# Rolling out the gather loops, deepening their buffers and re-staging the attention pipeline of a four-layer graph network

### Which function is being tuned?

```python
edge_index = jnp.stack([src, dst])                       # 53125 edges sorted by dst, 3125 nodes of 32 features
h = jnp.maximum(_layernorm(x, axis=-1), 0.0)
x = x + _L0_gnn_ref(h, src, dst, edge_type_20, ...)      # two relational layers, 20 edge types
h = jnp.maximum(_layernorm(x, axis=-1), 0.0)
x = x + _L1_gnn_ref(h, edge_index, 3125)                 # segment_sum(h[src], dst)
h = jnp.maximum(_layernorm(x, axis=-1), 0.0)
x = x + _L2_gnn_ref(h, edge_index, edge_attr_16, ...)    # two edge MLPs, one node MLP
h = jnp.maximum(_layernorm(x, axis=-1), 0.0)
x = x + _L3_gnn_ref(h, Wq, Wk, Wv, Wo, edge_index)       # attention over incoming edges, 4 heads of 8
...
# _L0: W_r = sum_b a[r,b] V[b];  h_v = sum over edges of x[src] @ W_{type} + x @ w_loop + bias, relu between the layers
# _L3:
scores = jnp.einsum('ehd,ehd->eh', q[dst], k[src]) * inv_sqrt_d
m = jax.ops.segment_max(scores, dst, num_segments=N)
e = jnp.exp(scores - m[dst])
denom = jax.ops.segment_sum(e, dst, num_segments=N)
msg = jax.ops.segment_sum(e[:, :, None] * v[src], dst, num_segments=N)
return x + (msg / jnp.maximum(denom, 1e-16)[:, :, None]).reshape(N, 32) @ Wo
```

### What was edited?

The relational passes get 10 buffers, the sum layer 6 and the attention 8 for the gathered rows (and 7, 6, 5 and 3 for its other tiles). Every POOL loop is unrolled, and its DMAs read their indices directly from the index array; DVE's copies and the waits on them are gone. In the sum layer 4 tiles of a group are picked and 7 gathered (3 and 8 before), DVE makes the source one-hot matrix ahead of the destination one, and PE picks for group g before it adds up group g - 1. The attention's last stage stands 5 steps behind its first; the maxima get a PSUM bank of their own, and 3 banks in place of 4 hold scores.

```diff
+GROUPS = T // G
+DEEP = 10
...
+        deep = {"rel1": DEEP, "rel2": DEEP, "att": 8, "sum": 6}
...
-                with pool.Fori(0, ROUNDS) as i:
-                    for b in range(BUFS):
-
-                        pool.wait_ge(indexed, i * BUFS + b + 1)
-                        pool.sem_inc(go, 1)
-                        for t in range(G):
-                            pool.indirect_dma_start(
-                                out=rows[b][:, t, :], out_offset=None, in_=table,
-                                in_offset=bass.IndirectOffsetOnAxis(ap=ibuf[b][:, t:t + 1], axis=0))\
-                                .then_inc(gathered[b], 16)
+                for g in range(GROUPS):
+                    if g >= DEEP:
+                        pool.wait_ge(used, g - DEEP + 1)
+                    for t in range(G):
+                        pool.indirect_dma_start(
+                            out=rows[g % DEEP][:, t, :], out_offset=None, in_=table,
+                            in_offset=bass.IndirectOffsetOnAxis(ap=index[:, g * G + t:g * G + t + 1], axis=0))\
+                            .then_inc(gathered[g % DEEP], 16)
...
-    G, PT, bufs = 11, 3, 4
+    G, PT, bufs = 11, 4, 6
...
@@ sum layer, DVE @@
-                            dve.wait_ge(used, g + 1)
-                            dve.tensor_copy(ibuf[b][:], s["idx_src"][:, bass.ds(g * G, GT)]).then_inc(indexed, 1)
...
+                    for g in range(groups):
+                        b = g % bufs
+                        dve.wait_ge(src_in[b], 16 * (g // bufs + 1))
+                        if g >= 2:
+                            dve.wait_ge(pick_done, g - 1)
+                        for c in range(NB):
+                            last = dve.tensor_scalar(which[g % 2][:, c, :], srcs[b][:], node[:, c:c + 1], None,
+                                                     ALU.is_equal)
+                        last.then_inc(which_ready, 1)
+                        if g >= bufs:
+                            dve.wait_ge(used, g - bufs + 1)
+                        for t in range(G):
+                            here = hot[b][:, t, :] if t < GT else hotb[b][:, t - GT, :]
+                            iota = s["iota"] if t < GT else s["iotab"]
+                            last = dve.tensor_scalar(here, iota[:], s["dstl"][:, g * G + t:g * G + t + 1], None,
+                                                     ALU.is_equal)
+                        last.then_inc(hot_ready, 1)
...
@@ sum layer, PE: add_up(g) waits for the picked and the gathered rows of group g @@
+                    for g in range(groups):
+                        pe.wait_ge(which_ready, g + 1)
+                        if g >= 2:
+                            pe.wait_ge(pick_taken, g - 1)
+                        for t in range(PT):
+                            for c in range(NB):
+                                last = pe.matmul(pp[g % 2][:, t * 3 * F:(t + 1) * 3 * F],
+                                                 which[g % 2][:, c, t * P:(t + 1) * P],
+                                                 top(hpart[:])[:, :, c * F:(c + 1) * F],
+                                                 start=(c == 0), stop=(c == NB - 1))
+                        last.then_inc(pick_done, 1)
+                        if g >= 1:
+                            add_up(g - 1)
+                    add_up(groups - 1)
...
@@ attention @@
-            PR = 4
+            PR = 3
+            DH_, DK, DO, DA, DM = 7, 8, 6, 5, 3
...
+                    for g in range(GROUPS):
+                        if g >= DK:
+                            pool.wait_ge(msg_taken, g - DK + 1)
+                        for t in range(G):
+                            pool.indirect_dma_start(
+                                out=KV[g % DK][:, t, :], out_offset=None, in_=d["kv"],
+                                in_offset=bass.IndirectOffsetOnAxis(ap=s["idx_src"][:, g * G + t:g * G + t + 1], axis=0))\
+                                .then_inc(gathered[g % DK], 16)
...
-                    def step(i, k):
-                        stage(indices, i, k, 0)
-                        stage(maxima, i, k, 2, range(0, G // 2))
-                        stage(gaps, i, k, 3)
-                        stage(onehots, i, k, 0)
-                        stage(messages, i, k, 3)
-                        stage(scores, i, k, 1)
-                        stage(maxima, i, k, 2, range(G // 2, G))
-                        stage(maxima_parts, i, k, 2)
-                    pipeline(dve, ROUNDS, step, 3)
+                    for i in range(GROUPS + LAST_LAG):
+                        stage(messages, i - 5)
+                        stage(maxima, i - 3, range(0, G // 2))
+                        stage(gaps, i - 4)
+                        stage(onehots, i)
+                        stage(maxima, i - 3, range(G // 2, G))
+                        stage(maxima_parts, i - 3)
+                        stage(scores, i - 1)
```

More of the change, by code:

```diff
@@ L151, in build @@
         }
-        s["moved"] = {name: [ctx.enter_context(nc.semaphore(f"{name}_moved{b}")) for b in range(BUFS)]
-                         for name in ("sort", "rel1", "rel2", "sum", "flow", "att")}
+        deep = {"rel1": DEEP, "rel2": DEEP, "att": 8, "sum": 6}
+        s["moved"] = {name: [ctx.enter_context(nc.semaphore(f"{name}_moved{b}")) for b in range(deep.get(name, BUFS))]
+                      for name in ("sort", "rel1", "rel2", "sum", "flow", "att")}
         with ExitStack() as with_records:
@@ L579, in add_up_pass @@
     with ExitStack() as st:
-        rows = [sb(st, f"{name}_rows{b}", [P, G, F]) for b in range(BUFS)]
-        ibuf = [sb(st, f"{name}_index{b}", [P, G], U32) for b in range(BUFS)]
-        hot = [sb(st, f"{name}_onehot{b}", [P, G, P]) for b in range(BUFS)]
+        rows = [sb(st, f"{name}_rows{b}", [P, G, F]) for b in range(DEEP)]
+        hot = [sb(st, f"{name}_onehot{b}", [P, G, P]) for b in range(DEEP)]
         acc = ps(st, f"{name}_acc", [P, 2 * BANK])
         gathered = s["moved"][name]
-        indexed, hot_ready, used, go = (sem(st, f"{name}_{n}") for n in ("indexed", "onehot_ready", "used", "waits"))
+        hot_ready, used = (sem(st, f"{name}_{n}") for n in ("onehot_ready", "used"))
         parts = init(st, acc)
@@ L589, in _ @@
             def _(pool):
-                with pool.Fori(0, ROUNDS) as i:
-                    for b in range(BUFS):
-                        pool.wait_ge(indexed, i * BUFS + b + 1)
-                        pool.sem_inc(go, 1)
-                        for t in range(G):
-                            pool.indirect_dma_start(
-                                out=rows[b][:, t, :], out_offset=None, in_=table,
-                                in_offset=bass.IndirectOffsetOnAxis(ap=ibuf[b][:, t:t + 1], axis=0))\
-                                .then_inc(gathered[b], 16)
+                for g in range(GROUPS):
[6 more added lines that the diff above has]
+                            .then_inc(gathered[g % DEEP], 16)
             @block.vector
             def _(dve):
-                for i in range(ROUNDS):
-                    for b in range(BUFS):
-                        g = i * BUFS + b
-                        dve.wait_ge(used, g + 1)
[L607 to L611, removed]
+                for g in range(GROUPS):
+                    if g >= DEEP:
+                        dve.wait_ge(used, g - DEEP + 1)
+                    for t in range(G):
+                        last = dve.tensor_scalar(hot[g % DEEP][:, t, :], s["iota"][:],
+                                                 s["dstl"][:, g * G + t:g * G + t + 1], None, ALU.is_equal)
+                    last.then_inc(hot_ready, 1)
                 if "dve" in parts:
@@ L616, in _ @@
             def _(pe):
-                pe.sem_inc(used, BUFS)
                 parts["pe"](pe)
                 regs = [pe.alloc_register(f"{name}_col{t}") for t in range(G)]
[L620 to L630, removed]
+                for g in range(GROUPS):
+                    pe.load(regs, s["dcol"][0:1, 0, g * G:(g + 1) * G])
+                    pe.wait_ge(hot_ready, g + 1)
+                    pe.wait_ge(gathered[g % DEEP], 16 * G * (g // DEEP + 1))
+                    for t in range(G):
+                        col = pe.snap(regs[t], min_val=0, max_val=(NB - 1) * F)
+                        last = pe.matmul(acc[:, bass.ds(col, F)], hot[g % DEEP][:, t, :], rows[g % DEEP][:, t, :],
+                                         start=False, stop=True, skip_group_check=True)
+                    last.then_inc(used, 1)
             if "sp" in parts:
@@ L714, in sum_layer @@
 def sum_layer(nc, a, s, d, sb, ps, sem, more):
-    G, PT, bufs = 11, 3, 4
-    rounds = T // G // bufs
-    assert rounds * bufs * G == T
+    G, PT, bufs = 11, 4, 6
+    groups = T // G
+    assert groups * G == T
     GT = G - PT
@@ L782, in sum_layer @@
             src_in = [sem(st2, f"sum_sources_in{b}") for b in range(bufs)]
```

(102 more changed lines are left out.)

237 lines of the change are left out of this document (92 added, 145 removed).

### What does the profiler show before the change?

The page is one execution under the profiler, slowest core; times in us unless marked ns, Lnnn a source line. Parts: engine busy times, 40 slices in busy tenths (PEclk is TensorE's granted clock), DMA queues, the critical chain, the costliest instruction groups (busy, mean ns, idle before and its releaser), DMA issues. The chain is left out here.

```text
span 4015.7 us, 58705 instructions
## 1 busy us (share of the span) xinstructions
PE 2205.6 (55%) x20301; PEld 1703.8 (42%) x20301; DVE 1905.4 (47%) x6164; ACT 476.9 (12%) x1072; POOL 2606.4 (65%) x2544
## 2 busy tenths in 40 slices
PE   0500000233333733333367777999999987878871
PEld 0300000233333533333366674666666655666651
DVE  8200000111112211111477775777777756999987
ACT  0100000000000100000000002222222212333320
POOL 3777777577777277777577774555555527777750
PEclk9555555555555555555577767999999987888885
DMA  4301110100001200000211110000000001111120
GB/s 90 90 7 7 8 7 7 55 14 13 13 14 13 86 13 13 14 13 14 21 22 22 22 20 12 11 10 11 10 10 10 11 4 29 28 28 28 28 22 4
DMA packets 122959, 85.86 MB, mean 21 GB/s; under 512 B 75092, under 2 KB 109016, under 8 KB 122456
## 3 DMA queue, kind: packets, MB, share of 16 engines
q0 software_dynamic: 80160, 46.17, 9.4%
q1 hardware_dynamic: 42552, 36.17, 3.1%
HBM read 54.41 MB, written 27.29 MB: 20 GB/s over the span
## 5 line engine op out<-in xcount | busy, mean ns | idle before, releaser
L596 POOL DMA_INDIRECT rel_rows<-message_table,rel_index x880 | 837.7, 952 | 365.1 <-issue 267.6
L628 PE MATMUL rel_acc<-rel_rows,rel_onehot 128*128 128x32 f32 x1760 | 398.0, 402 | 705.5 <-DMA rel_rows<-message_table,rel_index 705.5
L1000 POOL DMA_INDIRECT flow_x<-node_table,flow_index x440 | 442.1, 1005 | 399.4 <-DVE flow_index L1015 290.4
L628 PEld LDWEIGHTS rel_acc<-rel_rows,rel_onehot 128*128 128x128 f32 x1760 | 383.7, 330 | 719.8 <-issue 719.8
L360 POOL DMA_INDIRECT sorted_edges<-scatter_rows,scatter_index x425 | 504.5, 1187 | 131.8 <-issue 128.6
L1137 PE MATMUL flow_acc_bwd<-flow_onehot_j,flow_by_q 128*128 128x512 bf16 x2640 | 573.9, 337 | 0.0
L1355 POOL DMA_INDIRECT att_kv_rows<-kv_table,att_index x440 | 420.0, 955 | 140.9 <-issue 132.0
L796 POOL DMA_INDIRECT sum_rows<-node_table,sum_index x320 | 350.7, 1096 | 98.0 <-issue 94.8
L607 DVE COPY rel_index<-message_indices 128x8 uint32<-128x8 uint32 x110 | 21.1, 192 | 823.7 <-PE rel_acc L628 819.9
L661 PE MATMUL rel_acc<-w_loop,h_transposed 33*128 33x32 f32 x100 | 21.7, 398 | 578.0 <-DMA w_loop<-in_L_gnn_b 578.0
L829 DVE TENSOR_SCALAR sum_source_onehot<-sum_sources,sum_node_numbers 128x384 bf16<-128x384 f16 x1000 | 238.7, 315 | 100.3 <-PE p_sum_picked L858 99.2
(11 more groups left out here) (247 smaller groups left out, 3813.7 us busy)
## 6 DMA issues: line engine op xcount, KB each, us to landing
message_table<-message_rows SPq DMA_DIRECT2D x50, 320.0 KB, 2.1
rel_rows<-message_table,rel_index POOLq DMA_INDIRECT x880, 2.4
flow_x<-node_table,flow_index POOLq DMA_INDIRECT x440, 2.4
att_kv_rows<-kv_table,att_index POOLq DMA_INDIRECT x440, 2.4
sorted_edges<-scatter_rows,scatter_index POOLq DMA_INDIRECT x425, 2.6
sum_rows<-node_table,sum_index POOLq DMA_INDIRECT x320, 2.5
sorted_edges<-records SPq DMA_DIRECT2D x1, 4400.0 KB, 12.0
records<-sorted_edges SPq DMA_DIRECT2D x1, 4400.0 KB, 13.4
```

What stands on the lines that cost most here:

```text
L596: pool.indirect_dma_start(out=rows[b][:, t, :], out_offset=None, in_=table, in_offset=bass.IndirectOffsetOnAxis(ap=ibuf[b][:, t:t + 1], ax ...
L628: last = pe.matmul(acc[:, bass.ds(col, F)], hot[b][:, t, :], rows[b][:, t, :], start=False, stop=True, skip_group_check=True)
L1000: pool.indirect_dma_start(out=X[b][:, t, 0:F], out_offset=None, in_=d["nodes"], in_offset=bass.IndirectOffsetOnAxis(ap=ibuf[b][:, t:t + 1] ...
```

### How long did it take before?

| | |
|---|---|
| time, median of 3 runs | 4010.76 us (3998.03 to 4011.77) |
| profiled execution: time / span | 4017.53 us / 4015.7 us |
| POOL busy | 2606.4 us (65%) |
| PE / PEld busy | 2205.6 / 1703.8 us (55% / 42%) |
| DVE busy | 1905.4 us (47%) |
| ACT busy | 476.9 us (12%) |
| sum layer, first to last gather issued | 1960.6 to 2407.6 us |
| granted TensorE clock, mean | 0.688 of full speed |

### Did it help?

The edit cost 3.1% of the run time.

The changed kernel takes 4125.68 us (median of 10 runs, 4108.65 to 4145.22), the kernel before, on the same chip, 4002.35 us (10 runs): a ratio of 1.0307, 95% interval 1.0281 to 1.0333. It is slower by 123 us, and the forecast was 3980 us.

What follows compares the result with a forecast made beforehand. POOL's gather issue was taken to set the pace where the change acts. Net zero in the relational passes and attention and about 32 us saved in the sum layer gave 3980 us, range 3930 to 4035.

Steps and rivals of the forecast that it cites:

- three gather-bound passes: Relational passes and attention: 1320 gathers keep 1.25 us each, some 5 us better for lost waits on index copies.
- the attention's two more lags: Attention: two more lags cost about as much at its end as the some 5 us gained from lost waits.
- net there: zero: Relational passes and attention: some 5 us from lost waits, offset by the attention's added lags, no net change.
- POOL's full rate: Relational passes and attention: POOL's gather issue sets the pace, 0.95 us plus a 0.30 us gap, 1.25 us in all.
- 32 us for 40 gathers less: Sum layer: 280 gathers in place of 320, 10.3 us a group from 11.1, 40 x 0.8, about 32 us saved.
- the wait of a gather for DVE: Sum layer: gathers sometimes stand still for a whole one-hot run; 10.3 us a group taken, against 8.75 undisturbed.
- its strongest way to the other side: Sum layer: DVE holds up a gather in every group, 13.6 us a group, kernel about 4110 us; slower had chance 0.14.

### Why was the prediction wrong?

**The main cause.** The changed kernel took 4125.7 us and the one before 4002.4 (ratio 1.031) because the attention went from 10.08 to 11.92 us for each of its 55 groups. With the whole old attention put back, the changed kernel took 4020.6 us beside 4017.5. The new order of the steps closes a chain through two engines in each group of 8 tiles. PE writes each tile's scores into a PSUM bank (a score tile), and DVE frees the bank when it has taken the tile's maximum. PE can't start its fourth score tile before DVE's first maximum frees one of three banks, and DVE can't start that maximum before it has done the last group's final maximum (which needs PE's eighth tile), the next scores and the messages (the weighted rows that PE adds up). In one traced group PE's part took 7.95 us and DVE's 4.7, 12.7 us together, where POOL's 8 gathers need 10.0; all groups but the last few took 12.0 to 12.9. Two edits that each shorten this chain bear it out. With PE's picks of q rows (one-hot matmuls) in four short runs between the score tiles, in place of two runs of 12 matmuls, the ratio fell to 1.004 and the pace to 10.05 us. With DVE's messages moved off the chain it fell to 1.011 and 10.71 us. With both it was 1.002 and 9.92 us. The shares of order, picks and clock in the loss are not told apart: an edit that should have shortened the chain as well, all 24 picks in one run ahead of the fourth tile, left the ratio at 1.031, because this run took 3.28 us.

**What the forecast got wrong.** It said that the three gather-bound passes would keep 1.25 us for each gather, and that the attention's two more lags would cost only a few microseconds at its end: "net there: zero". For the relational passes that held (the last gather was issued at 1928.1 us before and at 1927.5 after, with 0.95 + 0.30 us each, unrolled or not). For the attention it failed. The forecast took POOL's full rate as a property of the pass. But in 100 us of the old attention DVE was busy for 91 us and PE for 80, so POOL set the pace by about one microsecond in ten, and the change laid out anew exactly the two engines right below it. It moved the scores next to the messages, put the picks between the last score tiles in runs of 12 and took away a score bank. None of this was priced.

**The clock made it dearer.** In the old attention PE's granted clock was 0.84 of full speed in the stretch compared, in the new one 0.66. The same score tile took 0.45 us at the high level of 2.4 GHz and 0.82 us at 1.2 GHz. In the run with short picks the clock was back at 0.84, and in the traced group 1.1 of the 2.3 us by which PE's part of the chain shrank go with it. What made it fall isn't settled. Two things are: 12 more matmuls in each group's wait, their product unused, left the ratio at 1.030, so PE's amount of work wasn't the limit; and with them the clock was 0.78 over 300 us in place of 0.68 while a group still took 11.57 us, so the lower clock alone isn't the loss.

**The bank alone is a smaller part.** Three score banks in the old attention, with all else as before, cost 1.0% (4056.4 against 4017.5 us). How much of the new attention's loss the bank carries stays open: with a fourth bank it took 4121.9 us (ratio 1.027, 11.57 us a group), but for that the adding up had to move to the end of the chain.

**The sum layer.** The forecast gave it 32 us for 40 gathers less, at 10.3 us a group. In the changed kernel's profile the first to last gather took 433 us against 447, 14 us less, and in nine profiles of the same code it was 433 to 478 us, 452 on average: no gain, as the run with the old attention says too (ratio 1.0014). The term that was too small is the wait of a gather for DVE. With 0.95 us for an undisturbed gather, the mean of 1096 ns was 47 us of delay in 320 gathers, and the new mean of 1247 ns is 83 us in 280. The 50 us that 40 gathers cost went there, for the greater part. The delay sits in a few gathers that stand beside a whole run of DVE's source one-hots (that DVE holds them is read from such rows; no run changed it alone):

```profile
1991.32 7.31 POOL L788 DMA_INDIRECT sum_rows<-node_table,src_indices  x1 [0.30 <-issue]
1991.79 6.64 DVE L811 TENSOR_SCALAR sum_source_onehot<-sum_sources,sum_node_numbers 128x512 bf16<-128x512 f16 x25
```

Before, 8 gathers took more than 2 us (3.1 to 6.5). In the nine profiles of the new code 13 to 20 did, 6.4 to 7.6 us each, and the layer's length goes with their number: 433 us with 13 of them, 450 and 452 with 16, 478 with 20. The forecast had named these gathers, and its strongest way to the other side was one in each of the 40 groups, with about 4110 us for the kernel. That the time came near this is chance: it came from another layer.

### What carries over to other kernels?

An engine that sets the pace by a tenth does so only as long as the engines below it keep their order: before re-staging a pipeline, write down for each engine what it does between two waits, and follow the chain once around. Spread work that the other engine needs only at the end of its step, such as the picks here, in short runs between the tiles that the other engine is waiting for, and change the order of both engines together; DVE's old order beside PE's new one took 4296 us. Deeper buffers for an engine that hardly waited bring nothing.

### What did the runs show of the hardware that was not expected?

- Matmuls whose column comes from a register were slower in long runs. Between 3500 and 3800 us PE's picks took 58.3 us for 720 in the old attention (runs of 6, 81 ns each, granted clock 0.85), 63.0 us for 708 in the new one with runs of 6 (89 ns, 0.84), 59.9 us for 576 in runs of 12 (104 ns, 0.68) and 83.9 us for 606 in one run of 24 (139 ns, 0.76). The clock may be part of the step to 104 ns, not of the one to 139. Ahead of the long run of 24 there was a gap of up to 0.65 us that no recorded wait explains.
- One GpSimd gather can stand still for a whole run of DVE's one-hot instructions: the longest took 6.5 us before and 7.6 us after, when DVE's run had grown from 384 to 512 columns; an undisturbed one takes 0.94. The Trainium skill has a rule for this in "DMA: Bandwidth & Descriptors", "SWDGE vs HWDGE vs iDMA": GpSimd writes its rings in SBUF, and DVE locks it out while it works in a mode that uses both ports. The lengths agree with that; no run here shows DVE's mode.
- The issue gap of 0.30 us between gathers was the same in a hardware loop and unrolled, with indices from a small buffer and from the full array.
